# Score passes with three single PSUM banks each and weighted sums in 256-query pieces, in a two-layer attention and expert kernel

## What was changed

- The second pass has banks 0 to 2, the first pass banks 3 to 5; both go round over all groups. Before, the second pass had banks 0 and 1, the first pass 2 to 5 (in layer 1 as two pairs).
- Layer 1's maxima, taken from two banks by one reduction, are taken from one bank each, with layer 0's operation and a tile of zeros in place of the mask.
- A weighted sum of a key tile (up to 512 queries) is split into pieces of at most 256 queries, placed at steps of their own (`PIECES`).
- In layer 0 the key tiles 1 (384 queries) and 3 (128 queries) of one head share a bank and one exponential, so that a group has 10 steps of 512 columns in place of 12. The exponentials of tile 2 go to a new buffer, `PT2`.
- The attention loops of ScalarE and VectorE are unrolled, and the steps at which copies, turns and gates happen are moved.

The hunks for the wider tile of zeros and its store are left out.

```diff
@@ -40,19 +40,30 @@
           ((2, 1, 3), (1, 4, 2), (0, 1, 1)))
 
 HEADS = (0, 2, 1, 3)
-STEPS = ([(kt, [h]) for kt in (0, 1) for h in HEADS] + [(kt, hs) for kt in (2, 3) for hs in ([0, 1], [2, 3])],
-         [(kt, [h]) for kt in range(4) for h in HEADS])
-
-SUMS = ({0: (2, True), 2: (3, True), 6: (0, False), 9: (1, False)},
-        {2: (3, True), 6: (0, False), 10: (1, False), 14: (2, False)})
-O_COPY = (4, 2)
-O_TURN = (8, 8)
-M_TURN = (3, 3)
-M_SPLIT = (4, 4)
-O_NORM = (9, 10)
-
-GATE = ((4, 7, 10), (4, 9, 14))
-ITEMS = (16, 8)
+
+STEPS = ([[(0, h)] for h in HEADS] + [[(1, h), (3, h)] for h in HEADS] + [[(2, 0), (2, 1)], [(2, 2), (2, 3)]],
+         [[(kt, h)] for kt in range(4) for h in HEADS])
+
+PIECES = ({7: (0, 0, ((0, 0, 256),)), 8: (0, 1, ((0, 256, 512),)),
+           0: (1, 0, ((1, 128, 384),)), 1: (1, 1, ((1, 384, 512), (3, 384, 512))), 2: (1, 1, ((2, 256, 512),))},
+          {7: (0, 0, ((0, 0, 256),)), 8: (0, 1, ((0, 256, 512),)),
+           10: (0, 0, ((1, 0, 256),)), 11: (0, 1, ((1, 256, 512),)),
+           14: (0, 0, ((2, 0, 256),)), 15: (0, 1, ((2, 256, 512),)),
+           2: (1, 0, ((3, 0, 256),)), 3: (1, 1, ((3, 256, 512),))})
+
+EXPS_FOR = ((4, 8, 10, 8), (4, 8, 12, 16))
+
+SUMMED = (3, 4)
+
+FREED = ((-2, -1, 0), (-1, 0, 1, 2))
+O_COPY = (3, 4)
+O_TURN = (9, 9)
+M_TURN = (1, 2)
+M_SPLIT = (2, 3)
+O_NORM = (9, 11)
+
+GATE = ((4, 7, 9), (4, 9, 14))
+NITEM = G * TB
 HALF = NB // 2
 
 
@@ -110,6 +121,14 @@
 def shared_banks(b):
 
     return (2, 3, 4) if isinstance(b, int) and b == NB - 1 else (1, 3, 6)
+
+
+turned_last = 2 * len(GATE[0])
+
+
+def turned_bank(b):
+
+    return 3 if b < turned_last else b % 2
 
 
 def parts_out(b, par):
@@ -178,6 +197,7 @@
         Qs = sb("Qs", [P, NG, 2, TB * P], BF16)
         Ks = sb("Ks", [P, NG, 2, TB * P], BF16)
         PT = sb("PT", [P, 2, G, TB * P])
+        PT2 = sb("PT2", [P, G, 2 * P])
 
         parts = [[t[:, :, :] for t in parts0],
                  [PT[:, 1, 1 + k, :].bitcast(BF16).rearrange("p (s t) -> p s t", s=2) for k in range(3)]]
@@ -247,6 +267,15 @@
 
             return kt * P if L == 0 else 0
 
+        def weights(L, kt, h, q0, q1):
+
+            if L == 1:
+                return PT[:, kt % 2, h, q0:q1]
+            if kt == 2:
+                return PT2[:, h, q0 - 2 * P:q1 - 2 * P]
+            at = (0, -P, None, 0)[kt]
+            return PT[:, kt % 2, h, q0 + at:q1 + at]
+
 
         @block.sync
         def _(sp):
@@ -470,7 +499,7 @@
 
                 def v_slot(b, g):
                     if not isinstance(b, int) or b:
-                        wait_apart(pool, s["pv_done"], 4 * (4 * b + g - 4) + 4, passed_dve)
+                        wait_apart(pool, s["pv_done"], SUMMED[L] * (4 * b + g - 4) + SUMMED[L], passed_dve)
                     src = v_sb[:, bass.ds(b * TB, TB), g * G * DH:(g + 1) * G * DH].rearrange(
                         "p k (h d) -> p k h d", h=G)
                     pool.tensor_copy(Vs[:, g, :, :, 0:DH], src).then_inc(s["v_ready"], 1)
@@ -608,7 +637,7 @@
                     act.copy(mhi[:, g, :], ps[0:G * TB, 7, 0:P]).then_inc(s["mh_ready"], 1)
 
                 def o_copy(b, g):
-                    act.wait_ge(s["pv_done"], 4 * (4 * b + g) + 4)
+                    act.wait_ge(s["pv_done"], SUMMED[L] * (4 * b + g + 1))
                     wait(act, s["oT_done"], 4 * b + g)
                     act.copy(oc[:, :], ps[:, 6, :]).then_inc(s["o_copied"], 1)
 
@@ -624,7 +653,7 @@
                 def copy_oT(b):
                     act.wait_ge(s["oT2_psum"], b + 1)
                     wait(act, s["s_psum"], b - 1)
-                    act.copy(oT[b % 2], ps[:, 2 + b % 2, :]).then_inc(s["oT2_ready"], 1)
+                    act.copy(oT[b % 2], ps[:, turned_bank(b), :]).then_inc(s["oT2_ready"], 1)
 
                 def attention(b0):
                     def batch(b):
@@ -632,15 +661,17 @@
                             t = 4 * b + g
                             first = isinstance(b, int) and b == b0 and g == 0
                             last = isinstance(b, int) and b == NB - 1 and g == NG - 1
-                            for i, (kt, hs) in enumerate(STEPS[L]):
+                            for i, parts_ in enumerate(STEPS[L]):
                                 act.wait_ge(s["st_ready"], n_steps * t + i + 1)
 
-                                wait(act, s["pv_done"], 4 * t + kt - 1)
-                                q0 = first_query(L, kt)
-                                src = ps[:, (n_steps * g + i) % 2, 0:len(hs) * (512 - q0)].rearrange(
-                                    "p (h t) -> p h t", h=len(hs))
-                                act.activation(PT[:, kt % 2, hs[0]:hs[-1] + 1, q0:], src, ACT.Exp, scale=SCALE[L]
-                                               ).then_inc(s["exp_done"], 1)
+                                kt, h = parts_[0]
+                                wait(act, s["pv_done"], SUMMED[L] * t + FREED[L][kt])
+                                src = ps[:, (n_steps * t + i) % 3, :]
+                                if L == 0 and kt == 2:
+                                    src, dst = src.rearrange("p (h t) -> p h t", h=2), PT2[:, h:h + 2, :]
+                                else:
+                                    dst = PT[:, kt % 2, h, :]
+                                act.activation(dst, src, ACT.Exp, scale=SCALE[L]).then_inc(s["exp_done"], 1)
                                 if i == O_COPY[L] and not first:
                                     o_copy(*prev(b, g))
                                 if i == M_TURN[L] and not last:
@@ -650,10 +681,8 @@
                                         gates()
                                     if L == 0 and i + 3 in GATE[L]:
                                         copy_oT((g - 2) * len(GATE[L]) + GATE[L].index(i + 3))
-                    batch(b0)
-                    with act.Fori(b0 + 1, b0 + HALF - 1) as b:
+                    for b in range(b0, b0 + HALF):
                         batch(b)
-                    batch(b0 + HALF - 1)
                     o_copy(b0 + HALF - 1, NG - 1)
                 m_hi(0, 0)
                 attention(0)
@@ -774,7 +803,7 @@
                     pe.wait_ge(s["sh_saved"], NB)
 
 
-                n_steps, n_items = len(STEPS[L]), ITEMS[L]
+                n_steps, n_items = len(STEPS[L]), NITEM
 
                 def first_pass(b, g, n):
 
@@ -782,18 +811,13 @@
                         pe.wait_ge(s[f"ld{g}"], BASE[L] + 64 * b + 64)
                     qt, h = first_item(n)
                     keys = (qt + 1) * P if L == 0 else TB * P
-                    if L == 0:
-
-                        wait(pe, s["s_used"], n_items * (4 * b + g) + n - 3)
-                    elif n % 2 == 0:
-
-                        wait(pe, s["s_used"], n_items * (4 * b + g) + n // 2 - 1)
-                    bank = 2 + n % 4 if L == 0 else 2 + n // 2 % 2 * 2 + h // 2
+                    at = n_items * (4 * b + g) + n
+                    wait(pe, s["s_used"], at - 2)
+                    bank = 3 + at % 3
                     r = half_rows(h, KS)
                     mm = pe.matmul(ps[:, bank, 0:keys], Qs[r, g, h % 2, qt * P:(qt + 1) * P], Ks[r, g, h % 2, 0:keys],
                                    start=True, stop=True)
-                    if L == 0 or n % 2 == 1:
-                        mm.then_inc(s["s_ready"], 1)
+                    mm.then_inc(s["s_ready"], 1)
 
                 def m_T(b, g):
                     pe.wait_ge(s["s_used"], n_items * (4 * b + g) + n_items)
@@ -812,19 +836,19 @@
                         mm = pe.transpose(ps[:, 7, n * P:(n + 1) * P], oc[:, n * P:(n + 1) * P], idb)
                     mm.then_inc(s["oT_done"], 1)
 
-                def weighted_v(b, g, kt):
+                def weighted_v(b, g, done, parts_):
 
                     t = 4 * b + g
-                    upto = max(i for i, (k, _) in enumerate(STEPS[L]) if k == kt) + 1
-                    pe.wait_ge(s["exp_done"], n_steps * t + upto)
-                    if kt == 0:
+                    pe.wait_ge(s["exp_done"], n_steps * t + max(EXPS_FOR[L][kt] for kt, _, _ in parts_))
+                    if parts_[0][:2] == (0, 0):
                         pe.wait_ge(s["v_ready"], t + 1)
                         wait(pe, s["o_copied"], t)
-                    q0 = first_query(L, kt)
-                    for h in range(G):
-                        mm = pe.matmul(ps[h * VW:(h + 1) * VW, 6, q0:], Vs[:, g, kt, h, :], PT[:, kt % 2, h, q0:],
-                                       start=(kt == 0), stop=(kt == TB - 1), skip_group_check=True)
-                    mm.then_inc(s["pv_done"], 1)
+                    for kt, q0, q1 in parts_:
+                        for h in range(G):
+                            mm = pe.matmul(ps[h * VW:(h + 1) * VW, 6, q0:q1], Vs[:, g, kt, h, :], weights(L, kt, h, q0, q1),
+                                           start=(kt == 0 and q0 == 0), stop=(kt == TB - 1), skip_group_check=True)
+                    if done:
```

(62 more changed lines are left out.)

## The computation

```python
x = L0_attn_x
xn = _layernorm(x, axis=-1)
s = _L0_attn_ref(xn, L0_attn_wq, L0_attn_wk, L0_attn_wv, L0_attn_wo)   # 16 heads of 8, rope, causal mask, output projection
g = _silu(_L0_ffn_ref(xn, ...))                                        # the best of 8 experts for each token
x = x + s * g
xn = _layernorm(x, axis=-1)
s = _L1_attn_ref(xn, L1_attn_Wq, L1_attn_bq, L1_attn_Wk, L1_attn_bk)   # 16 heads of 8, v = k, no mask
g = _silu(_L1_ffn_ref(xn, ...))                                        # the best 2 of 8 experts, and a shared one
x = x + s * g

# the core of both attentions
scores = jnp.einsum('bhqd,bhkd->bhqk', Q, K) * scale
scores = jnp.where(causal_mask, -jnp.inf, scores)                      # layer 0 only
attn = jax.nn.softmax(scores, axis=-1)
out = jnp.einsum('bhqk,bhkd->bhqd', attn, V)
```

## The kernel as it stood

| what | before |
|---|---|
| measured, median of 3 runs | 1469.34 us (1468.71 to 1478.88) |
| profiled execution, its own time | 1471.9 us |
| span of its profile | 1470.1 us |
| granted clock of TensorE, mean | 0.855 |
| busy: TensorE matmul (PE) / VectorE (DVE) / ScalarE (ACT) | 78% / 58% / 46% |
| exponentials, line 642 | 896, mean 566 ns |
| maxima of layer 1, line 1166, two banks in one | 256, mean 1220 ns |
| maxima of layer 0, line 1159, one bank each | 512, mean 485 ns |
| weighted sums, line 825, records | 2048, mean 597 ns |
| VectorE's small operations of a group in layer 1, lines 1172, 1179, 1182 | mean 269, 247 and 291 ns |

### Profiler output for the unedited kernel

How to read it: one execution, slowest core, us unless ns; L and a number is a source line. 1 busy time by engine, 2 the same in 40 slices (tenths; PEclk the granted TensorE clock), 3 DMA queues, 4 the chain that set the end, 5 groups by cost and what they waited for, 6 DMA issues and landing times. The chain is left out here.

```text
span 1470.1 us, 25972 instructions
## 1 busy us (share of the span) xinstructions
PE 1144.9 (78%) x7887; PEld 574.6 (39%) x7888; DVE 858.5 (58%) x2024; ACT 676.7 (46%) x1249; POOL 351.9 (24%) x386
## 2 busy tenths in 40 slices
PE   5646899989957999679954568888999963388886
PEld 3322344459823444446620112222888830012221
DVE  7684477765524777243582448887444432378873
ACT  1322356542223666545512347776222232267775
POOL 6653400000044110132244620000000046533300
PEclk9875599999975899789965669999999975689997
DMA  7571111148822111404621111112688832111102
GB/s 247 205 260 37 51 35 45 35 115 214 216 59 57 35 43 26 140 27 157 200 91 39 51 40 34 34 34 73 171 215 212 215 85 54 53 34 34 33 12 58
DMA packets 132960, 138.82 MB, mean 94 GB/s; under 512 B 17664, under 2 KB 98048, under 8 KB 132864
## 3 DMA queue, kind: packets, MB, share of 16 engines
q1 hardware_dynamic: 126720, 125.01, 29.4%
q0 software_dynamic: 6144, 12.60, 3.0%
HBM read 80.92 MB, written 49.81 MB: 89 GB/s over the span
## 5 line engine op out<-in xcount | busy, mean ns | idle before, releaser
L642 ACT ACTIVATE PT<-ps 128x512 f32<-128x512 f32 (+1 forms) x896 | 474.1, 566 | 416.5 <-remote 156.1
L864 PE MATMUL ps<-Qs,Ks 50*128 50x512 bf16 (+3 forms) x1024 | 347.3, 380 | 210.0 <-issue 101.1
L1166 DVE TENSOR_REDUCE mx<-ps 128x2 f32<-128x1024 f32 x256 | 305.2, 1220 | 191.7 <-PE ps L793 95.7
L793 PE MATMUL ps<-Ks,Qs 48*128 48x512 bf16 (+3 forms) x1024 | 339.8, 387 | 21.3 <-DVE mx L1159 9.8
L1159 DVE CUSTOM_DVE_ANT_0 dump<-ps,cst 128x384 bf16<-128x384 f32 (+3 forms) x512 | 230.2, 485 | 136.3 <-PE ps L793 95.3
L864 PEld LDWEIGHTS ps<-Qs,Ks 50*128 50x128 bf16 x1024 | 87.5, 95 | 546.0 <-ACT PT L642 316.7
L825 PE MATMUL ps<-PT,Vs 128*32 128x512 f32 (+3 forms) x2048 | 266.8, 597 | 4.0 <-ACT PT L642 1.4
L476 POOL COPY Vs<-v_sb 128x128 f32<-128x128 f32 (+1 forms) x64 | 18.4, 292 | 838.3 <-PE ps L825 512.3
L672 ACT ACTIVATE PT<-PT 128x1024 f32<-128x1024 f32 x62 | 65.6, 1057 | 184.3 <-DVE PT L1248 184.3
L1248 DVE TENSOR_TENSOR PT<-ps,we 128x1024 f32<-128x1024 f32 x62 | 75.9, 1224 | 99.0 <-PE ps L932 99.0
L942 PE MATMUL ps<-we,PT 128*128 128x128 f32 x992 | 122.8, 277 | 4.5 <-DMA we<-in_e_dram 2.2
(11 more groups left out here) (155 smaller groups left out, 1094.2 us busy)
## 6 DMA issues: line engine op xcount, KB each, us to landing
we<-in_e_dram SPq DMA_DIRECT2D x62, 320.0 KB, 3.7
Qs<-qk_d SPq DMA_DIRECT2D x128, 96.0 KB, 2.3
Ks<-qk_d SPq DMA_DIRECT2D x128, 96.0 KB, 2.3
we<-in_e_dram SPq DMA_DIRECT2D x39, 258.0 KB, 2.8
xe<-xs_d SPq DMA_DIRECT2D x62, 128.0 KB, 3.1
ys_d<-ye SPq DMA_DIRECT2D x62, 128.0 KB, 3.5
xs_d<-zero SPq DMA_DIRECT2D x14, 512.0 KB, 6.6
qk_d<-part SPq DMA_DIRECT2D x16, 384.0 KB, 2.9
```

What stands on the lines that cost most here:

```text
L642: act.activation(PT[:, kt % 2, hs[0]:hs[-1] + 1, q0:], src, ACT.Exp, scale=SCALE[L]).then_inc(s["exp_done"], 1)
L793: mm = pe.matmul(ps[:, bank, 0:keys], Qs[r, g, h % 2, qt * P:(qt + 1) * P], Ks[r, g, h % 2, 0:keys], start=True, stop=True)
L864: mm = pe.matmul(ps[:, bank, c0:c0 + 512 - q0], Ks[r, g, h % 2, kt * P:(kt + 1) * P], Qs[r, g, h % 2, q0:], start=True, stop=(L == 1), ski ...
L1166: dve.tensor_reduce(mx[:, g, h:h + 3:2, qt], ps[:, bank:bank + 2, :], AX.X, ALU.max).then_inc(s["s_used"], 1)
```

## Timing with the edit

Slower: a run takes 6.5% more time than it did.

| | before | after |
|---|---|---|
| measured, median of 10 runs each | 1469.85 us (1462.01 to 1478.88) | 1566.09 us (1563.51 to 1568.63) |
| ratio after / before | | 1.065, 95% interval 1.0622 to 1.0678 |
| span of the profile | 1470.1 us | 1563.7 us |
| granted clock of TensorE, mean | 0.855 | 0.750 |
| TensorE matmul, busy | 1144.9 us, 78% | 1295.9 us, 83% |

A forecast was written before the change was run, and what follows sets the result against it. VectorE was to limit the second layer's attention; in the first, TensorE was near its limit and limiting at half clock. Savings of 26 + 13 = 39 us off 1469 gave 1430 us, range 1395 to 1465 us.

The forecast's parts named there:

- the clock at the start of a stage: First layer's attention: at half clock, where the stages begin, TensorE limits and nothing is won; called the large uncertainty.
- Its strongest way to a slower kernel: Maxima waiting for TensorE eat second layer's gain; three banks cost first layer 16 us: 1485 us; slower given 0.12.
- Its 13 us for layer 0: First layer's attention: merged tiles save two exponentials and two steps; 0.4 us taken for each of 32 groups.
- 11.1 us a group: Second layer's attention: VectorE becomes the limit; single maxima 0.61 us apart, three small operations and waits make about 10.9 us.
- ScalarE's wait behind a sum: Second layer's attention: 0.89 us idle, four times a group, should go with three banks and half-sums of about 0.64 us.
- The saving: Second layer's attention: a group falls from 11.9 to 11.1 us, 0.8 us in each of 32 groups, 26 us.

## Looking back

### Why the prediction was wrong

**The main cause.** The change spread the weighted sums of layer 0 over steps of their own, and with that TensorE's clock did not rise from half in the steady groups of layer 0's attention: granted clock 0.50, 15.1 us a group in place of 9.9 us, 111 us more in the two halves. With the pieces of a key tile put at one step, and nothing else altered, the kernel took 1431.20 us in place of 1566.09 us; the kernel before took 1462.84 us on the chip of that run and 1469.85 us on that of the changed kernel. With the sums of layer 0 cut and spread in the kernel before, and nothing else, it took 1613.95 us in place of 1462.84 us. Both directions give the same cause, each in one run but in both halves of layer 0, and no other part of the change is needed for it.

**The step that failed** is the one on the clock at the start of a stage. The prediction held that TensorE limits at half clock, that nothing is won there, and that half clock is where the stages begin. It treated this as a matter of the start, as in the kernel before, where layer 0's groups were down to 9.9 us from the fifth on, and its sum has no term for it; that missing term measured 111 us. It did not ask what ends half clock. In the kernel before the clock rose some 2 us behind a sum of 512 queries, 1.93 us without a break, and the change cut exactly these. The prediction named the clock at the start of each stage as its large uncertainty, but its range of 1395 to 1465 us had no room for a start that lasts through the stage. Its strongest way to a slower kernel, maxima of 0.69 us or more that wait for TensorE and a bank too few, did not happen: the maxima came 0.61 us apart in layer 1, and with one bank fewer layer 0's groups were still shorter than before once the clock was up, 9.5 us.

**The busy share was a poor guide to the clock.** In 40 us of layer 0's first half TensorE is busy for 39.06 us at 0.50 after the change, for 37.22 us at 0.96 before it. The Trainium skill says, on the page "TensorE: Matmul & The Clock Gate", part 1, section "What's actually happening", that "the default state is throttled, and activity releases the throttle". The two levels that the section gives, half and full clock, agree with the 0.50 and 1.00 of the rows here. That busyness releases the lower one, as the section has it, does not hold here for busy time as the records count it, 39.06 of 40 us; the measurement decides.

**What was right, and what was luck.** The group times of the two layers at full clock were close. For layer 0 the prediction took a group from 10.0 to 9.6 us; with the pieces together it fell from 9.9 to 9.5 us, and with the pieces apart, where a matmul added for nothing had raised the clock, to 9.3 us. Its 13 us for layer 0 were 18 us with the pieces together (184 and 210 us for the halves, before 193 and 218, on another chip). For layer 1 it took 11.1 us a group, with VectorE as the limit through maxima 0.61 us apart; measured are 11.0 us, and VectorE's maxima fill 73.3 of 80 us in the middle of a half. ScalarE's wait behind a sum, 0.89 us, was to vanish and fell to 0.32 us.

That layer 1 gave 27.5 us in place of 26 is luck in part. The saving was put at 0.8 us in each of 32 groups; it was 1.3 us, since a group before took 12.4 us and not the 11.9 us read from one window, but only in 21 steady groups, and the others together gained nothing. The 1430 us of the prediction are met by luck in part too: with the pieces of a key tile together the kernel took 1431.20 us, but the kernel before took 1462.84 us on that chip, so the change in that form saved 32 us and not 39.

**What stays open.** Which feature of an unbroken stretch the chip reacts to is not settled. A matmul added for nothing, of 2.07 us at half clock, raised the clock at once in one stage, late in two and not in three tries in another; with whole sums put back into the changed kernel, five stretches of 1.93 us passed at half clock in the first half of layer 0 before it came up behind the next. It was only shown that such a stretch can raise the clock, that stretches of 1.08 us in layer 0's order did not do so in any of the changed kernel's 23 steady groups there, and that a raised clock can hold there without longer ones. The two experiments that carry the main cause ran once each, and those with the added matmul too.

### What to carry to other kernels

When a change cuts TensorE's longest unbroken work into pieces and spreads it, look in the trace before at what TensorE did just ahead of each rise of the granted clock; if it is this work, the clock may never come up, and a stage that TensorE limits may take half as long again, as here with 15.1 us in place of 9.9 us a group. Pieces can be kept small for the sake of buffers and still run one behind the other: here that alone was worth about 135 us. Read the clock per stage first when a result is off by more than any term of the sum.

### What the runs showed of the hardware that was not expected

The same order of instructions in layer 0's attention ran steadily at either clock: 15.1 us a group at 0.50, and 9.3 us at 1.00 once matmuls added for nothing had raised it, for nine groups behind the last of these. And added work made the changed kernel faster: with 32 matmuls more it took 1496.83 us in place of 1566.09 us.
